# Inverse roots and expert tables of a fused attention and expert kernel split over two expert steps

## The diff under test

`roots` is cut behind the inverse root itself: what follows (the reciprocal of the projection's norm and the scale and shift of the rows) becomes `roots_out`, called in the next step of the mixed stretch (in the last case in the same one). `next_table` gets a `yield` in its middle and is run in two consecutive steps. Everything behind them in `drain` moves by one step on all engines; the last table now covers steps 40 and 41 instead of 39, and a second bank pair is used from tile 38 instead of 37. GpSimd's scatter of token tiles 3 to 6 stays in its steps, the one of tile 7 moves from step 39 to 40. No arithmetic changes.

```diff
-        GU_ALONE, HT_ALONE = 37, 39
+        GU_ALONE, HT_ALONE = 38, 40
...
-                if s == 39:
+                if s == 40:
                     for _ in scatter(step(7, 2), J):
...
                 root_and(other, S.root_step, 9, 1, t, fill, slice(0 if th else 2 * TT, 3 * TT if tr else 2 * TT))
+
+            def roots_out(th, tr):
+
+                nh, nr = slice(0, 2 * TT), slice(2 * TT, 3 * TT)
                 if th:
 
                     link = chained(S.h_step, 2, th)
...
                 now_done(start - TABLES[k - 1])
                 what_is_left(last)
+                yield
                 experts_of(start, n)
                 rows_from(start, n, S.tables)
...
+            parts = {}
+
+            def table_part(k, at, s):
+
+                if s == at:
+                    parts[k] = next_table(k)
+                if s in (at, at + 1):
+                    next(parts[k], None)
...
                 if s == 3:
+                    roots_out(step(5, 2), step(4, 2))
+                if s == 4:
                     turn_back(step(6, 2))
...
-                if s == 8:
-                    next_table(1)
-                if s == 10:
+                table_part(1, 9, s)
+                if s == 11:
                     drive(step(7, 2))
                     residual(step(5, 2))
...
-                if s == 32:
+                if s == 33:
                     roots(step(8, 2), None, step(7, 2), lambda gap: list_rows(step(6, 2), gap))
-                if s == 33:
-                    next_table(4)
-                if s == 36:
+                    roots_out(None, step(7, 2))
+                table_part(4, 34, s)
+                if s == 37:
                     route(step(7, 2), no_gap)
-                if s == 38:
+                if s == 39:
                     list_rows(step(7, 2), no_gap)
                     dve.wait_ge(S.c_slot, NT)
                     vec_.tensor_copy(list_end[:], next_free[:]).then_inc(S.ends, 1)
-                if s == 39:
-                    next_table(5)
+                table_part(5, 40, s)
```

More of the change, by code:

```diff
@@ L635, in drain @@
             def drain(s):
-                if s == 3:
+                if s == 4:
                     h_norm(step(5, 2))
-                if s == 4:
+                if s == 5:
                     row_norm(step(4, 2))
-                if s == 5:
+                if s == 6:
                     rT_out(step(4, 2))
-                if s == 7:
+                if s == 8:
                     square(step(6, 2))
-                if s == 8:
+                if s == 9:
                     o_norm(step(5, 2))
-                if s == 9:
+                if s == 10:
                     weights(step(4, 2))
-                if s == 14:
+                if s == 15:
                     h_norm(step(6, 2))
-                if s == 15:
+                if s == 16:
                     row_norm(step(5, 2))
-                if s == 16:
+                if s == 17:
                     rT_out(step(5, 2))
-                if s == 20:
+                if s == 21:
                     square(step(7, 2))
-                if s == 21:
+                if s == 22:
                     o_norm(step(6, 2))
-                if s == 22:
+                if s == 23:
                     weights(step(5, 2))
-                if s == 25:
+                if s == 26:
                     h_norm(step(7, 2))
-                if s == 26:
+                if s == 27:
                     row_norm(step(6, 2))
-                if s == 27:
+                if s == 28:
                     rT_out(step(6, 2))
-                if s == 30:
+                if s == 31:
                     o_norm(step(7, 2))
-                if s == 31:
+                if s == 32:
                     weights(step(6, 2))
-                if s == 33:
+                if s == 34:
                     row_norm(step(7, 2))
-                if s == 34:
+                if s == 35:
                     rT_out(step(7, 2))
-                if s == 37:
+                if s == 38:
                     weights(step(7, 2))
@@ L1034, in slot @@
                     roots(at(2), at(2), at(3), (lambda gap: list_rows(at(4), gap)) if at(4) else nothing)
+                    roots_out(at(2), at(3))
                 if at(1):
@@ L1140, in drain @@
                 if s == 3:
+                    roots_out(step(5, 2), step(4, 2))
+                if s == 4:
                     turn_back(step(6, 2))
-                if s == 4:
+                if s == 5:
                     times_phi(step(5, 2))
-                if s == 5:
+                if s == 6:
                     turn(step(7, 2))
-                if s == 6:
+                if s == 7:
                     out_stats(step(5, 2))
-                if s == 7:
+                if s == 8:
@@ L1149, in drain @@
                     ln_out(step(5, 2), lambda gap: route(step(4, 2), gap))
-                if s == 8:
-                    next_table(1)
-                if s == 10:
+                table_part(1, 9, s)
+                if s == 11:
                     drive(step(7, 2))
                     residual(step(5, 2))
-                if s == 11:
+                if s == 12:
                     x2_stats(step(5, 2))
-                if s == 12:
+                if s == 13:
                     roots(step(6, 2), step(6, 2), step(5, 2), lambda gap: list_rows(step(4, 2), gap))
@@ L1159, in drain @@
                 if s == 14:
-                    next_table(2)
-                if s == 16:
+                    roots_out(step(6, 2), step(5, 2))
+                table_part(2, 15, s)
+                if s == 17:
                     scan(step(7, 2))
-                if s == 17:
+                if s == 18:
                     turn_back(step(7, 2))
-                if s == 18:
+                if s == 19:
                     times_phi(step(6, 2))
-                if s == 19:
+                if s == 20:
@@ L1168, in drain @@
                     out_stats(step(6, 2))
-                if s == 20:
+                if s == 21:
                     ln_out(step(6, 2), nothing)
-                if s == 21:
+                if s == 22:
                     route(step(5, 2), no_gap)
-                if s == 22:
+                if s == 23:
                     residual(step(6, 2))
                     x2_stats(step(6, 2))
-                if s == 23:
+                if s == 24:
                     roots(step(7, 2), step(7, 2), step(6, 2), lambda gap: list_rows(step(5, 2), gap))
@@ L1178, in drain @@
                 if s == 25:
-                    next_table(3)
-                if s == 27:
+                    roots_out(step(7, 2), step(6, 2))
+                table_part(3, 26, s)
+                if s == 28:
                     times_phi(step(7, 2))
-                if s == 28:
+                if s == 29:
                     out_stats(step(7, 2))
-                if s == 29:
+                if s == 30:
                     ln_out(step(7, 2), nothing)
-                if s == 30:
+                if s == 31:
@@ L1453, in drain @@
                     pe.wait_ge(S.tables, 3)
-                if s == 27:
+                if s == 28:
                     rows_T(step(6, 2))
-                if s == 28:
+                if s == 29:
                     logits_mm(step(6, 2))
-                if s == 31:
+                if s == 32:
                     count(step(6, 2))
-                if s == 32:
                     pe.wait_ge(S.tables, 4)
-                if s == 34:
+                if s == 35:
                     rows_T(step(7, 2))
-                if s == 35:
+                if s == 36:
                     logits_mm(step(7, 2))
-                if s == 37:
+                if s == 38:
                     count(step(7, 2))
@@ L1470, in drain @@
                     pe.wait_ge(S.tables, 5)
+                if s == 41:
                     pe.wait_ge(S.c_slot, NT)
```

## What the kernel has to compute

```python
x = x + _layernorm(attn(_layernorm(x)))       # x: (16, 256, 128)
x = x + _layernorm(moe(_layernorm(x)))

def attn(x):                                  # B, 256, 128
    psi, phi = complex(x @ W_psi.T + b_psi), complex(x @ W_phi.T + b_phi)
    U = sigmoid(x @ W_gate.T + b_gate) * psi
    H = causal convolution of U along the tokens with exp(lam * t * |dt|)   # by FFT
    return (complex(_proj(H.real), _proj(H.imag)) * conj(phi)).real
    # _proj(z) = (z - mean) / (sqrt(var) + 1e-6)

def moe(x):                                   # 8 experts, hidden 512, top 2
    top_v, top_i = top_k(x @ gate_w.T, 2); probs = softmax(top_v)
    for each expert e:
        hidden = silu(x @ wg[e].T) * (x @ wu[e].T)
        out += (weight of e) * (hidden @ wd[e].T)
```

## Where the time went without the edit

| | |
|---|---|
| time, median of 3 runs | 424.55 us (423.7 to 424.68) |
| profiled execution | 423.25 us, span 421.4 us |
| busy: TensorE / VectorE / ScalarE / GpSimd | 78% / 70% / 58% / 42% |
| TensorE busy, 151 to 300 us | 136.2 of 149 us, granted clock 1.00 |
| TensorE busy, 300 to 380 us | 80 of 80 us |
| VectorE busy, 151 to 300 us | 103.6 of 149 us |
| rows of an expert tile (`x_in<-lists`), issue to landing | 1.9 us in the median |
| `e_T` starts, tiles 40, 45, 48 | 291.45, 305.88, 314.4 us |

### Its profile

How to read it: one execution, slowest core, us unless ns; L and a number is a source line. 1 busy time by engine, 2 the same in 40 slices (tenths; PEclk the granted TensorE clock), 3 DMA queues, 4 the chain that set the end, 5 groups by cost and what they waited for, 6 DMA issues and landing times.

```text
span 421.4 us, 8047 instructions
## 1 busy us (share of the span) xinstructions
PE 329.3 (78%) x1977; PEld 270.4 (64%) x1977; DVE 294.2 (70%) x1128; ACT 243.6 (58%) x666; POOL 176.5 (42%) x245
## 2 busy tenths in 40 slices
PE   0667176757586878979899989998999999995570
PEld 0245163736384666968797878797888888884230
DVE  6899999999999888577766777746333333330396
ACT  3843437575757558465838676755665656663054
POOL 0000000066666438624784477478863443444000
PEclk9999586878777799999999999999999999998695
DMA  7622011021210114111111122213421111100945
GB/s 215 222 75 75 16 61 46 28 57 71 69 59 25 30 41 103 46 32 53 53 52 50 41 64 64 53 59 89 109 64 51 53 40 51 50 22 31 313 138 149
DMA packets 30108, 30.77 MB, mean 73 GB/s; under 512 B 4352, under 2 KB 24832, under 8 KB 30064
## 3 DMA queue, kind: packets, MB, share of 16 engines
q1 hardware_dynamic: 25744, 21.33, 18.1%
q0 software_dynamic: 4320, 8.92, 6.5%
HBM read 18.23 MB, written 12.01 MB: 72 GB/s over the span
## 4 chain that ended last, share of the span: by engine, by line
PE 54%; DVE 30%; issue 7%; ACT 5%; DMA 2%; POOL 0%; SPq 0%; DVEq 0%; POOLq 0%; ACTq 0%
PE ps L1387 20%; PE ps L1404 12%; PE ps L1394 6%; PE ps L1296 3%; DVE g L836 3%; DVE rot L816 3%; DVE stats L772 3%; PE ps L1482 2%; DVE front L1212 2%; PE ps L1320 2%; PE ps L1321 2%; PE ps L1307 2%; PE ps L1378 1%; PE ps L1337 1%; DMA w_hi<-results 1%
## 5 line engine op out<-in xcount | busy, mean ns | idle before, releaser
L414 POOL DMA_INDIRECT lists<-rows,slot_u x64 | 78.9, 1233 | 19.6 <-issue 19.4
L1404 PE MATMUL ps<-w_down,h_T 128*128 x568 | 75.2, 275 | 0.9 <-ACT y_out L622 0.9
L445 POOL DMA_INDIRECT results<-y_out,x_in x71 | 70.1, 988 | 12.8 <-POOL carrier L444 10.3
L1212 DVE TENSOR_TENSOR front<-ps,x_c 128x512 f32<-128x512 f32 x71 | 49.0, 690 | 37.9 <-PE ps L1387 33.6
L1404 PEld LDWEIGHTS ps<-w_down,h_T 128*128 128x128 f32 x568 | 69.0, 192 | 1.3 <-issue 1.3
L1387 PE MATMUL ps<-w_hi,pb_hi 128*128 x142 | 62.4, 439 | 4.9 <-DVE front L1212 4.9
L617 ACT ACTIVATE h_T<-ps 128x512 f32<-128x512 f32 x71 | 42.7, 601 | 32.3 <-PE ps L1394 32.1
L1206 DVE TENSOR_TENSOR pb_rows<-ps,pb_hi 128x128 fp32r<-128x128 f32 x71 | 20.4, 288 | 56.4 <-ACT pb_hi L607 56.4
L1387 PE MATMUL ps<-w_lo,pb_hi 128*128 x142 | 56.1, 395 | 0.0
L1387 PE MATMUL ps<-w_hi,pb_rows 128*128 x142 | 56.0, 394 | 0.0
L612 ACT ACTIVATE x_c<-ps 128x512 f32<-128x512 f32 x71 | 43.1, 607 | 21.4 <-PE ps L1387 21.3
(11 more groups left out here) (172 smaller groups left out, 646.1 us busy)
## 6 DMA issues: line engine op xcount, KB each, us to landing
x_in<-lists SPq DMA_DIRECT2D x71, 65.0 KB, 1.9
raw<-experts SPq DMA_DIRECT2D x8, 512.0 KB, 4.1
w_hi<-results SPq DMA_DIRECT2D x8, 512.0 KB, 7.2
w_down<-experts SPq DMA_DIRECT2D x8, 256.0 KB, 4.8
out<-xt SPq DMA_DIRECT2D x8, 256.0 KB, 2.5
results<-y_out,x_in POOLq DMA_INDIRECT x71, 2.3
lists<-rows,slot_u POOLq DMA_INDIRECT x64, 2.4
lists<-raw SPq DMA_DIRECT2D x8, 65.0 KB, 1.9
```

What stands on the lines that cost most here:

```text
L414: nc.gpsimd.indirect_dma_start(lists, bass.IndirectOffsetOnAxis(ap=slot_u[:, t.mod, j:j + 1], axis=0), rows[:, t.mod, j // TOPK, j % TOPK, ...
L445: nc.gpsimd.indirect_dma_start(results, bass.IndirectOffsetOnAxis(ap=x_in[:, t.mod, DEST:DEST + 1].bitcast(U32), axis=0), y_out[:, t.mod % ...
L1212: vec_.tensor_tensor(hidden[:, t.mod % 2, :], ps_gu(t, 1), silu[:, t.mod % 2, :], ALU.mult).then_inc(S.m_h, 1)
L1404: last = pe.matmul(ps_y, h_T[:, t.mod % 2, c * P:(c + 1) * P], w_down_cols[:, bass.ds(col + c * D, D)], start=(c == 0), stop=(c == IC - 1))
```

## Forecast, written ahead of the run

TensorE was taken to bound the kernel, with 12.8 us of waits for VectorE the most to gain. Tables about 7 us plus roots 1.5 us make 8.5 us, less about 1.3 us for a load: 417.3 us, range 414.3 to 421.3 us.

## On the chip

Faster: a run takes 1.3% less time than it did.

The changed kernel takes 418.94 us (median of 6 runs, 418.14 to 419.92) against 424.24 us (6 runs, 423.3 to 424.76): ratio 0.9874, 95% interval 0.986 to 0.9888, a gain of 5.3 us. Forecast were 417.3 us, a gain of 7.3 us, and a range of 414.3 to 421.3 us.

The account below looks back on a forecast made before the run.

Parts of the forecast that it names:

- VectorE's waits: From 151 to 300 us TensorE waits 12.8 us for VectorE, 7.9 before tile transpose, 4.9 before gate matmul: the most gainable.
- tables in two pieces: Cutting each 4.1 us VectorE table over two steps removes about 1.4 us TensorE idling each; five give about 7 us.
- a VectorE piece of 2.4 us: Table pieces of about 2.4 and 1.7 us should fit 2.84 us steps: 1.9 us left, about 1 us more slack.
- The roots: Roots some 4 us long lose about 0.8 us to the next step; 0.4 us each for four, 1.5 us together.
- The load of tile 45: Load behind scatter and eight list ends; TensorE about 3.3 us sooner uses up 2.6 us slack; about 1.3 us cost.
- The way to the other side: Loads of tiles 40 to 48 2 to 3 us late, waits behind moved norms: 426.5 us; slower 0.08.

## Review

### Why the prediction was right in direction and range and too high in gain

**That VectorE's waits were the thing to gain.** The prediction said that TensorE bounds the mixed stretch and loses 12.8 us there, all to VectorE. That held in the main: the waits fell to 8.6 us and the stretch from first to last tile transpose from 225.49 to 220.12 us, which is the whole measured gain of 5.3 us. But waits are not all of it: 4.2 us of waits went, and the other 1.2 us are steps beside them that became shorter. And the engine named in a wait was not always its source, as the tables show.

**The main cause: tables in two pieces.** The kernel became faster mainly because `next_table`, a block of 4.1 us on VectorE, no longer stands whole ahead of the work that TensorE waits for. With the five tables put back whole and everything else of the change kept the time rises from 418.94 to 423.78 us; the cut is worth 4.8 us by these medians, 4.3 us by the ratios to the kernel before and 4.5 us by the stretch. The prediction gave it about 7 us, the 1.4 us of one table taken five times. Their waits before were 1.16, 1.38, 1.38, 0.82 and 1.51 us, 6.25 us in all, of which 3.7 us went. The first and the last table bring 3.3 of the 4.5 us, tables 2, 3 and 4 only 0.3 to 0.5 us each. This is the step that failed: the prediction took a VectorE piece of 2.4 us to fit in a step because it fits VectorE's own slack, and did not look at what ScalarE does in that step. It does fit: the first piece took about 2.3 us. But at tables 2 and 3 ScalarE normalises the convolution's output for 2.17 us ahead of the copy that VectorE needs next, VectorE idles (for 1.11 us at table 3) with its piece done, and 0.95 us of wait stay at each; at table 4 a norm of the rows of 2.07 us stands in that place and 0.63 us stay, which is read from the trace and was not tried. With half of the 2.17 us norm left out, for three token tiles, the 0.95 us went at both tables and at one step without a table, and the time fell by another 1.7 us, to 417.21 us (2.8 us by the ratios, 1.9 us by the stretch); with half of the norm left out and the tables whole the waits at tables 2 and 3 stayed at 1.25 and 1.26 us. So at these tables the longer of two blocks in a step counts: the 4.1 us table hid the 2.2 us norm, and cutting the table showed it.

**The roots.** The prediction gave 1.5 us for cutting off 0.8 us of each of four; the change cuts three, as the fourth goes on in the same step. Putting the three back costs 2.0 us with whole tables (425.76 less 423.78; 1.7 us by the ratios, 1.9 us by the stretch) and 2.7 us with cut tables (421.64 less 418.94; 1.9 us by the ratios, 2.55 us by the stretch, of which 0.7 us is a late load). So they are worth about 1.9 us by the stretch, and the term was about 0.4 us too small.

**The delay by one step.** The prediction's sum had no term for it. It costs about 1 us: with tables and roots whole and only the delay left the kernel took 425.76 us against 424.51 us, 1.2 us more by the medians and 0.7 us by the ratio (1.0017, 1.0002 to 1.0032), and the stretch is 1.0 us longer. About half of it is the norm of token tile 5, which moved into a step where ScalarE first weighs an output tile (waits of 0.95 instead of 0.41 us; with half of that norm left out they are gone).

The three terms by the stretch from first to last transpose, each on top of the one before: delay 225.49 to 226.47 us (+0.98), tables cut 222.67 us (-3.80), roots cut 220.12 us (-2.55), together -5.37 us. With the roots cut first the stretches are 226.47, 224.58 (-1.89) and 220.12 us (-4.46). The two orders differ by the 0.7 us of the late load in the kernel of 222.67 us; without it both give about 4.5 us for the tables and 1.9 us for the roots.

**The load of tile 45.** The prediction took about 1.3 us off for it, as the loads hang behind the scatter and eight list ends. Its own numbers give less: TensorE 3.3 us sooner against 2.6 us of slack is 0.7 us, and the 3.3 us stand for two tables' waits, which at 1.4 us each are 2.8 us. SyncE's queue in the changed kernel:

```profile
283.47 1.49 SPq L344 DMA_DIRECT2D x_in<-lists  x2
...
298.89 15.18 SPq L344 DMA_DIRECT2D x_in<-lists  x9
```

The load goes out at 298.89 us and the transpose starts at 301.38 us, 2.49 us later, with no wait; before, it was 4.53 us. TensorE thus came 2.0 us sooner and not 3.3, as the waits of tables 4 and 5 were 0.82 and 1.51 us and 1.7 us of them went. With the median landing time of 1.9 us, as the prediction took it, the slack shrank from 2.6 to 0.6 us, so the direction was right and the cost was nothing. But this very load took 2.1 to 2.9 us to land in the four traces that record its landing. In the kernel with the roots whole and the tables cut it took 2.9 us where TensorE wanted it after 2.57 us: a wait of 0.36 us, and two steps 0.7 us longer together. The changed kernel was spared that by how fast its load landed, not by its schedule. The page "DMA: Bandwidth & Descriptors" of the Trainium skill, section "Anatomy of one DMA — SWDGE (gpsimd) path", gives a transfer issued by GpSimd a fixed cost of about 2.0 us beside a part that grows with its bytes. These loads are issued by SyncE; their median of 1.9 us for 65 KB is close to it, and the 2.9 us of the one load is well above.

**The way to the other side.** The prediction had 426.5 us for the case that late loads and waits behind the moved norms give back all that the cuts bring. Both exist, but small: the delay with its moved norm costs about 1 us, and late loads cost nothing in the changed kernel.

What stays open: the waits of 0.95 us ahead of steps 9 and 22 (8 and 21 before), which the change left alone, were not tried. The trace has ScalarE's squares of the convolution output ahead of the copy at step 9, for about 2.0 us, and VectorE idle for 0.83 us behind them. Why the load of tile 45 landed in 2.1 us in one kernel and in 2.9 us in another is open too.

### What to carry to other kernels

In a pipeline in which several engines each take filler work in a step, the budget of a step is that of every engine: before a block on one engine is cut, lay the filler of the other engines in the same step beside it, since the second longest sets what the cut brings: here cutting a table brought 1.8 us with no norm on ScalarE beside it, 1.5 us beside one of 1.73 us and 0.3 to 0.5 us beside norms of 2.07 and 2.17 us. Where the busiest engine waits for an engine that was itself idle just before, follow that idle time to its own releaser. And time the schedule's shift by itself: here moving work one step later cost about 1 us, though nothing in it was longer. And where a schedule leans on a load, its slack is to be taken against the slowest landing of such a load that the traces show, not against the median.

### What the runs showed that was not expected

Halving a ScalarE norm of 2.17 us at two tables brought nothing while each table, a 4.1 us block on VectorE, stood whole in the same step: TensorE's waits there stayed at 1.25 and 1.26 us (ratio to the kernel before 0.9977 against 0.9976). Once the tables were cut the same halving took away all of the 0.95 us that were left at each.

And the load that became late was not issued late. In the changed kernel TensorE wanted the rows of tile 45 after 2.49 us and did not wait; with the roots put back whole it wanted them after 2.57 us and waited 0.36 us, because that load took 2.9 us to land.
